# Row maxima of attention scores: six tiles folded in one instruction into a buffer of their own, and another order of banks in the first head

## The chip, the cores and the metric

One Trainium2 chip, 8 of its cores, each with one graph of the batch and the same program; no core talks to another. The metric is the device time of the slowest core in microseconds (us), the median over runs.

## The reference, cut to what matters

Four graph layers follow each other on a graph of 1024 nodes with 128 features and a dense 1024 x 1024 adjacency matrix that is mostly zero. Each normalises its input, applies a rectifier, and adds its result to x. Layer 0 is an aggregation with a two-layer network, layer 1 a normalised aggregation with one linear map. Layer 2, with which this document deals, is attention with 8 heads of 16 features:

```
q, k, v  = h @ W_q.T, h @ W_k.T, h @ W_v.T            (split into 8 heads of 16)
scores   = q k^T / sqrt(16) + adj * W_e[head]
scores   = where(adj, scores, -inf)
attn     = softmax(scores, axis=-1)
x        = x + (attn @ v, heads joined) @ W_o.T
```

Layer 3 is graph attention with 4 heads, whose additive scores are mixed with a softmax of adj.

## The kernel before, in words

Everything stays in SBUF; the node axis is cut into T = 8 row tiles of P = 128. PSUM is four units U[0] to U[3] of 1024 float32 each (two banks), so the four units are all of it. The program writes the order of every engine by hand, and semaphores join the engines. Each use of a unit is entered ahead in a table (`use(unit, key)`), in order: TensorE may write a unit when the entry before it has been read (`wait_free`), and readers wait until it is full (`wait_full`). The order of entries of one unit is thus the order in which it changes hands.

**The max stage**, between the projections of layer 2 and its scores. For a softmax along rows each row needs a shift at least as large as its greatest score. For every head h and row tile t, TensorE multiplies q and k of the head in bfloat16 (L873, two matmuls of 512 columns). For tiles 0 and 1 (DIRECT = 2) VectorE reads the unit itself and adds the mask and takes the maximum in one instruction (`direct_max`, L1253). For tiles 2 to 7 TensorE adds the mask by an identity matmul (L878), ScalarE copies the tile in bfloat16 into `folds` (L511 from L608), which lies in the ring of score tiles, with one set of six tiles for even heads and one for odd ones, and VectorE reduces the copy by halves: `fold(h, step)` at L1234. Steps 0 and 1 take three tiles each and halve 1024 columns to 512; steps 2 to 4 take all six and halve to 256, 128 and 64 columns, all in place (L1245); step 5 is a reduction (L1243) of 64 columns into `mx`. Each fold counts on the semaphore `folded`, in the order of the list `fold_order`. A fold that reads what the one before has written waits for it by that semaphore.

TensorE's order of tiles (`max_order`) is 0, 2, 1, 3, 4, 5, 6, 7 in head 0 and 0, 2, 3, 4, 1, 5, 6, 7 in the others. `MAX_UNITS` gives the unit of each of them: before, 2 and 1 for the first two and then 2, 1, 0, 3 in turn, so that in head 0 tile 4 is in unit 0 and tile 5 in unit 3, and in later heads both direct tiles are in unit 0. In head 0 the bfloat16 parts of k and q are taken out between the tiles: `k_bits(k)` of VectorE (L1224) and `q_bits(k)` of ScalarE (L591) read units 0 and 3, and the subtraction of a part (`take_out`, L834) writes them again. After head 5 the shifts of heads 0 to 3 are transposed into unit 2 (`turn_shifts(0)`, L853), copied out by ScalarE (`shift_row`, L552) after its six tiles of head 5, and sent through DRAM into the row of `qs` that adds them to the scores. The same is done for heads 4 to 7 after the last fold, through unit 3.

VectorE's order in head h (loop at L1265): direct 0; steps 1 and 2 of head h - 1; direct 1; step 0 of head h; steps 3, 4 and 5 of head h - 1. In head 0, copies of key parts, a reciprocal and the mask of tile 7 (L1202) stand at the places of the folds. `shifts_of(0)` (L1260 to L1263) follows in head 4, `shifts_of(1)` after the last head. ScalarE waits, before it copies the tiles of head h, until step 5 of head h - 2 is done (L605), as they share a buffer.

**The score stage** begins at once after `shifts_of(1)`: VectorE adds the weighted bias to each score tile (L1302, 64 of them), ScalarE takes the exponential (L620), TensorE multiplies with v (L889). POOL makes the biases `pm` from adjacency columns, with `m0` as scratch (L450 to L456): the first ahead of the max stage, the second once the last shift is written. The last stage, with the matmuls at L1024, is layer 3.

**Buffers that the diff moves.** `m0` is POOL's scratch and later a weight; `tmpT` holds a transposed aggregate in layers 0 and 1, the turned output after the scores and a row of decays in layer 3; `xin` holds the input of the kernel until layer 1 and a scratch in layer 3. Each is 1024 float32 wide.

Of the kernel before, what the change touches and what calls it, by code (L numbers as in the profile page):

```python
# [8 lines left out]
BF16 = mybir.dt.bfloat16  # L9
I32 = mybir.dt.int32  # L10
ALU = mybir.AluOpType
ACT = mybir.ActivationFunctionType
AX = mybir.AxisListType

P = 128
# [9 lines left out]
def graph_layers(nc, x_in, adj_rows, adj_cols, small_in, early_in, late_in, turned_in, out, scratch, shifts, rho_row, sizes):  # L25

    _, T, D = x_in.shape
    N = T * P
    C1, H, H3 = sizes["hidden"] // P, sizes["heads"], sizes["gat_heads"]
    HD = D // H  # L30
    HALF = 512
# [18 lines left out]
    def use(unit, *key):  # L50
        uses[key] = (unit, count[unit])
        count[unit] += 1
# [15 lines left out]
    use(3, "q", 1)  # L68

    DIRECT = 2  # L70
    MAX_UNITS = [2, 1] + [[2, 1, 0, 3][n % 4] for n in range(H * T - 2)]

    def max_order(h):
        return [0, 2, 3, 4, 1, 5, 6, 7] if h else [0, 2, 1, 3, 4, 5, 6, 7]

    for h in range(H):
        for i, t in enumerate(max_order(h)):
            use(MAX_UNITS[h * T + i], "max", h, t)
            if (h, i) == (0, 3):
# [3 lines left out]
            use(2, "maxT", 0)  # L83
    use(3, "maxT", 1)

    FOLDS = 6
    fold_order = []
    for h in range(H):
        fold_order += [(h - 1, 1), (h - 1, 2), (h, 0), (h - 1, 3), (h - 1, 4), (h - 1, 5)] if h else [(h, 0)]
    fold_order += [(H - 1, step) for step in range(1, FOLDS)]  # L90
    use(2, "v")
    use(2, "pv", 0)
    use(3, "pv", 1)
# [31 lines left out]
    with ExitStack() as ctx:  # L125
        def sb(name, shape, dt=F32):
            return ctx.enter_context(nc.sbuf_tensor(name, shape, dt))

        def sem(name):
            return ctx.enter_context(nc.semaphore(name))  # L130
# [45 lines left out]
        adjT = sb("adjT", [P, T, N])  # L176
        pm = sb("pm", [P, 2 * 2 * N])
        hb = pm[:, :].rearrange("p (t c) -> p t c", t=T)
        m0 = sb("m0", [P, N])
        w3a = m0[:, 0:H3 * P]  # L180
        stacks = sb("stacks", [P, 2 * H * N], BF16)
        qs = stacks[:, 0:H * N].rearrange("p (h n) -> p h n", h=H)
# [16 lines left out]
        folds = flat.bitcast(BF16).rearrange("p (s k n) -> p s k n", s=2, k=RING)  # L199
        misc = sb("misc", [P, 3 * N])  # L200
        parts = misc[:, :].bitcast(BF16).rearrange("p (s k n) -> p s k n", s=2, k=PARTS)
        va = sb("va", [P, T, H, 32])
        xin = sb("xin", [P, T, P])
        x = sb("x", [P, T, P])
        hN = sb("hN", [P, T, P])
        hT = sb("hT", [P, N])
        tmpT = sb("tmpT", [P, N])
        caT = sb("caT", [P, N])
        amT = caT
        rho = [misc[:, k * N:(k + 1) * N] for k in range(3)] + [tmpT[:, :]]  # L210
# [6 lines left out]
        mx = sb("mx", [P, H, T])  # L217
# [49 lines left out]
        folded = sem("folded")  # L267
# [14 lines left out]
        pm_ready = sem("pm_ready")  # L282
# [38 lines left out]
        def wait_read(eng, *key):  # L321

            u, n = uses[key]
            eng.wait_ge(free[u], n + 2)

        def wait_fold(eng, h, step):
            eng.wait_ge(folded, fold_order.index((h, step)) + 1)

        def apart(eng):
            eng.sem_inc(passed, 1)  # L330
# [171 lines left out]
        def _(act):  # L502
# [6 lines left out]
            def to_sbuf(dst, *key):  # L509
                u = wait_full(act, *key)  # L510
                freed(nc.scalar.activation(dst, u[:, :], ACT.Copy), *key)  # L511
# [77 lines left out]
            def q_bits(k):  # L589
                u = wait_full(act, "q", k)  # L590
                nc.scalar.activation(parts[:, 0, k, :], u[:, :], ACT.Copy, scale=SCALE).then_inc(q_part, 1)  # L591
                act.wait_ge(q_part, k + 1)
                act.sem_inc(free[uses[("q", k)][0]], 1)
# [8 lines left out]

            for h in range(H):
                if h >= 2:
                    wait_fold(act, h - 2, FOLDS - 1)  # L605
                for n, t in enumerate(max_order(h)):
                    if t >= DIRECT:
                        to_sbuf(folds[:, h % 2, t - DIRECT, :], "max", h, t)  # L608
                    if h == 0 and n in (1, 3):
                        q_bits(n // 2 + 1)  # L610
                if h == 5:
                    shift_row(0)
# [3 lines left out]
            for b, (j, g) in enumerate(BLOCKS):  # L616
                for h4 in range(HG):
                    n = b * HG + h4
# [75 lines left out]
            h = H3 - 1  # L694
            elu_exp(h - 1)
            act.wait_ge(elu_done, h)
            for k, part in enumerate(ACC_PARTS):
                c = slice(part[0] * P, (part[-1] + 1) * P)
# [354 lines left out]
        def _(dve):  # L1053
            V = nc.vector
            steps = [0]

            def own(ins):

                steps[0] += 1
                ins.then_inc(own_dve, 1)  # L1060
                dve.wait_ge(own_dve, steps[0])
# [169 lines left out]
            k_bits(0)  # L1231


            def fold(h, step):  # L1234
                width = HALF >> max(step - 1, 0)
                if step < 2:
                    wait_read(dve, "max", h, DIRECT + 3 * step + 2)
                    f = folds[:, h % 2, 3 * step:3 * step + 3, :]
                else:
                    wait_fold(dve, h, step - 1)  # L1240
                    f = folds[:, h % 2, 0:T - DIRECT, :]
                if step == FOLDS - 1:
                    ins = V.tensor_reduce(mx[:, h, DIRECT:T], f[:, :, 0:2 * width], AX.X, ALU.max)  # L1243
                else:
                    ins = V.tensor_tensor(f[:, :, 0:width], f[:, :, 0:width], f[:, :, width:2 * width], ALU.max)  # L1245
                ins.then_inc(folded, 1)

            def direct_max(h, t):
# [5 lines left out]
                                             mx[:, h, t:t + 1]), "max", h, t)  # L1254

            def shifts_of(c):
                wait_fold(dve, 4 * c + 3, FOLDS - 1)
                wait_read(dve, "max", 4 * c + 3, DIRECT - 1)
                g = slice(4 * c, 4 * c + 4)
                own(V.tensor_tensor(mneg[:, g, :], wpos[:, g].unsqueeze(2).to_broadcast([P, 4, T]),  # L1260
                                    amax.unsqueeze(1).to_broadcast([P, 4, T]), ALU.mult))
                own(V.tensor_tensor(mneg[:, g, :], mneg[:, g, :], mx[:, g, :], ALU.add))
                V.tensor_scalar(mneg[:, g, :], mneg[:, g, :], -1.0, None, ALU.mult).then_inc(mneg_ready, 1)  # L1263

            for h in range(H):  # L1265
                direct_max(h, 0)
                if h:
                    fold(h - 1, 1)
                    fold(h - 1, 2)
                else:  # L1270
                    k_bits(1)
                direct_max(h, 1)
                if h == 0:
                    k_bits(2)
                    dve.wait_ge(adj_sum, T)
                    V.reciprocal(re, esum)
                    mask(7)
                fold(h, 0)
                if h:
                    fold(h - 1, 3)  # L1280
                    fold(h - 1, 4)
                    fold(h - 1, 5)
                if h == 4:
                    shifts_of(0)
            for step in range(1, FOLDS):
                fold(H - 1, step)
            shifts_of(1)

# [6 lines left out]
            for b, (j, g) in enumerate(BLOCKS):  # L1295
                dve.wait_ge(pm_ready, j + 1)
                for h in range(HG * g, HG * g + HG):
                    n = b * HG + h % HG
                    u = wait_full(dve, "score", j, h)
                    if n >= len(score_tiles):  # L1300
                        dve.wait_ge(tile_used, n - len(score_tiles) + 1)
                    ins = V.scalar_tensor_tensor(score_tile(n), pm[:, bass.ds(sign[h] + (j % 2) * 2 * N, N)],  # L1302
                                                 wabs[:, h:h + 1], u[:, :], ALU.mult, ALU.add)
# [10 lines left out]
            for k in range(NH):  # L1314
# [3 lines left out]
                for g in range(2):  # L1318
                    ins = V.tensor_tensor(hN[:, k * HT:(k + 1) * HT, g * 4 * HD:(g + 1) * 4 * HD].rearrange("p t (h d) -> p t h d", h=4),
                                          o4[:, g, :, :, 0:HD], rden[:, g, :, :].unsqueeze(3).to_broadcast([P, HT, 4, HD]), ALU.mult)  # L1320
# [90 lines left out]
            for h in range(H3):  # L1411
                for j in range(T):
                    n = h * T + j
# [13 lines left out]
                    if h and j == 3:  # L1427
                        dve.wait_ge(tile_used, W0 + h * T)
                        for part in ACC_PARTS:
                            ins = invert(h - 1, part)  # L1430
# [3 lines left out]
            h = H3 - 1  # L1434
# [69 lines left out]
```

## Time and profile before

| | us |
|---|---|
| median of 3 runs | 311.38 |
| lowest and highest run | 310.27, 312.28 |
| the profiled execution, its own time | 311.45 |
| span of its slowest core (core 7) | 309.6 |
| spans of all cores | 305.8 to 309.6 |

The profile is one execution, shown on its slowest core. Its span is from the first to the last instruction; the execution's own time holds what lies around it too. A row of the timeline gives the start and the duration in us, the engine, the line, the operation, what it writes and reads, how many instructions are merged in the row, and in brackets the engine's idle time before it with what ended it. The start of an instruction can lie a little before the end of the one before it on the same engine. The end of a matmul is modelled.

### The profile page before, as it was taken

What the parts mean: (1) busy time and instruction counts of PE and PEld (TensorE: products, weight loads), DVE (VectorE), ACT (ScalarE), POOL (GpSimd) and SP (SyncE); (2) the same over time, 40 slices, a digit from 0 to 9 for tenths busy, and PEclk for the clock granted to TensorE, in tenths of its full rate; (3) what the DMA queues carried; (4) which work ended last, traced back from release to release, by engine and by line L of the source; (5) the groups of instructions that cost most, each with busy time, mean ns of one, the idle gap of its engine ahead of it and who ended that gap; (6) DMA issues with size and microseconds to landing.
All of it is one profiled execution on the core that took longest, in us unless ns stands there. A gap on an engine that the chain in (4) does not pass through costs nothing.

```text
span 309.6 us, 4350 instructions; the slowest of 8 cores (305.8 to 309.6 us)
## 1 busy us (share of the span) xinstructions
PE 282.1 (91%) x1582; PEld 156.4 (51%) x1582; DVE 256.4 (83%) x425; ACT 224.3 (72%) x271; POOL 128.5 (42%) x75
## 2 busy tenths in 40 slices
PE   5899999898999899798899989978999999999992
PEld 4355646733443344621111111136643779999992
DVE  1725799886999999999999999977345969999985
ACT  1664748757998887588888888857669766979612
POOL 1591289630000000699988889991760000000000
PEclk9599999999999999999999999999999999999999
DMA  6999600003799500000000000000005200000001
GB/s 159 322 313 347 211 0 0 3 10 130 161 134 135 72 4 0 2 4 0 0 0 3 0 0 2 1 0 0 2 2 185 88 0 2 0 3 0 2 0 68
DMA packets 7096, 18.32 MB, mean 59 GB/s; under 512 B 914, under 2 KB 1458, under 8 KB 7074
## 3 DMA queue, kind: packets, MB, share of 16 engines
q1 hardware_dynamic: 7076, 18.06, 22.6%
q8 instruction: 12, 0.20, 0.3%
q14 instruction: 8, 0.07, 0.1%
HBM read 15.70 MB, written 2.13 MB: 58 GB/s over the span
## 4 chain that ended last, share of the span: by engine, by line
DVE 41%; PE 40%; issue 11%; ACT 4%; DMA 2%; POOL 1%; DVEq 0%; POOLq 0%
PE U L1024 18%; DVE ring L1302 11%; DVE ring L1245 7%; DVE U L1253 6%; PE U L738 5%; DVE adjN L1302 5%; DVE stat L1137 3%; PE U L972 3%; PE U L715 3%; PE U L1020 2%; ACT adjT L632 2%; DMA xin<-x_tiles 2%; POOL stat L431 1%; DVE st L1070 1%; PE U L873 1%
## 5 line engine op out<-in xcount | busy, mean ns | idle before, releaser
L1024 PEld LDWEIGHTS U<-stacks,ring 128*128 128x128 f32 x512 | 57.6, 192 | 1.4 <-issue 1.4
L1024 PE MATMUL U<-stacks,ring 128*128 128x129 f32 x512 | 57.7, 275 | 0.0
L1302 DVE SCALAR_TENSOR_TENSOR ring<-pm,col,U 128x1024 f32<-128x1024 f32 x44 | 53.1, 1274 | 0.2 <-issue 0.2
L450 POOL TENSOR_SCALAR m<-adjT 128x1024 f32<-128x1024 f32 x8 | 29.1, 3633 | 54.4 <-DVE mneg L1263 53.2
L620 ACT ACTIVATE ring<-ring 128x1024 f32<-128x1024 f32 x44 | 46.5, 1057 | 6.8 <-DVE ring L1302 1.6
L511 ACT ACTIVATE ring<-U 128x1024 bf16<-128x1024 f32 x48 | 45.5, 1028 | 7.5 <-PE U L878 3.6
L715 PE MATMUL U<-stacks 97*128 97x512 bf16 x128 | 38.7, 384 | 8.9 <-DVE ring L1302 5.5
L873 PE MATMUL U<-adjN,misc 128*128 128x512 bf16 x128 | 35.5, 379 | 2.6 <-DVEq L1226 1.5
L738 PE MATMUL U<-adjT,hN 128*128 128x512 f32 x64 | 32.6, 647 | 3.6 <-ACT hN L506 3.6
L715 PEld LDWEIGHTS U<-stacks 97*128 97x128 bf16 x128 | 7.4, 97 | 48.5 <-DVE ring L1302 30.8
L1245 DVE TENSOR_TENSOR ring<-ring 128x1536 bf16<-128x1536 bf16 (+2 forms) x40 | 29.6, 755 | 1.9 <-ACT ring L511 1.3
L878 PE MATMUL U<-adjN,identB 128*128 128x512 bf16 x96 | 28.5, 379 | 0.0
L1302 DVE SCALAR_TENSOR_TENSOR adjN<-pm,col,U 128x1024 f32<-128x1024 f32 x20 | 24.3, 1273 | 0.0
L889 PE MATMUL U<-ring,va 128*32 128x512 f32 x176 | 23.2, 604 | 0.0
L620 ACT ACTIVATE adjN<-adjN 128x1024 f32<-128x1024 f32 x20 | 21.1, 1057 | 2.7 <-DVE adjN L1302 0.3
L873 PEld LDWEIGHTS U<-adjN,misc 128*128 128x128 bf16 x128 | 11.7, 98 | 19.6 <-DVE mx L1253 3.2
L431 POOL TENSOR_TENSOR stat<-stat,col 128x2 f32<-128x2 f32 (+1 forms) x11 | 9.7, 879 | 26.7 <-DVE stat L1076 26.7
L455 POOL TENSOR_TENSOR pm<-m,adjT 128x1024 f32<-128x1024 f32 x8 | 19.0, 2379 | 4.0 <-DVEq L1292 3.6
L738 PEld LDWEIGHTS U<-adjT,hN 128*128 128x128 f32 x64 | 12.3, 208 | 15.6 <-issue 14.9
L1421 DVE SCALAR_TENSOR_TENSOR ring<-stacks,td,adjT 128x1024 f32<-128x1024 f32 x16 | 19.8, 1276 | 0.0
L456 POOL TENSOR_TENSOR pm<-m,adjT 128x1024 f32<-128x1024 f32 x8 | 19.1, 2383 | 0.0
L488 POOL TENSOR_TENSOR adjT<-adjT,caT 128x1024 f32<-128x1024 f32 x8 | 18.7, 2385 | 0.1
(185 smaller groups left out, 456.6 us busy)
## 6 DMA issues: line engine op xcount, KB each, us to landing
adjT<-adj_cols SPq DMA_DIRECT2D x8, 512.0 KB, 10.6
adjN<-adj_rows SPq DMA_DIRECT2D x8, 512.0 KB, 18.2
stacks<-scratch_qk_parts SPq DMA_DIRECT2D x12, 256.0 KB, 13.0
scratch_qk_parts<-misc SPq DMA_DIRECT2D x2, 768.0 KB, 5.3
misc<-scratch_rho SPq DMA_DIRECT2D x3, 512.0 KB, 4.8
late_sb<-late SPq DMA_DIRECT2D x1, 900.0 KB, 20.5
xin<-x_tiles SPq DMA_DIRECT2D x2, 256.0 KB, 6.1
tmpT<-scratch_rho SPq DMA_DIRECT2D x1, 512.0 KB, 5.7
```

Source lines behind the costliest of these rows:

```text
L450: nc.gpsimd.tensor_scalar(m0[:, :], adjT[:, j, :], 0.0, MASKED, ALU.is_equal, ALU.mult).then_inc(m0_ready, 1)
L511: freed(nc.scalar.activation(dst, u[:, :], ACT.Copy), *key)
L620: nc.scalar.activation(score_tile(n), score_tile(n), ACT.Exp).then_inc(weights, 1)
L715: last = pe.matmul(half(u, i), lhsT, half(rhs, i), start=True, stop=True)
L738: last = pe.matmul(half(u, k), hN[:, m, :], half(adjT[:, m, :], k), start=(m == 0), stop=(m == T - 1 and k == 0), skip_group_check=True)
L873: last = pe.matmul(half(u, i), parts[:, 0, 0, t * P:(t + 1) * P], half(kh[h], i), start=True, stop=t < DIRECT)
L878: last = pe.matmul(half(u, i), identB[:, :], half(maskN[t], i), start=False, stop=True)
L889: last = pe.matmul(pv[32 * h4:32 * h4 + 32, k * HALF:(k + 1) * HALF], va[:, j, HG * g + h4, :], half(score_tile(b * HG + h4), k), start=(j ...
L1024: return pe.matmul(acc_of(h, t), ring[:, j, t * P:(t + 1) * P], vals[:, j, h, :], start=(j == 0 and t in (0, 3, 6)), stop=(j == T - 1), sk ...
L1245: ins = V.tensor_tensor(f[:, :, 0:width], f[:, :, 0:width], f[:, :, width:2 * width], ALU.max)
L1302: ins = V.scalar_tensor_tensor(score_tile(n), pm[:, bass.ds(sign[h] + (j % 2) * 2 * N, N)], wabs[:, h:h + 1], u[:, :], ALU.mult, ALU.add)
L1421: V.scalar_tensor_tensor(ring[:, j, :], rd[n % RD], td[:, j, h:h + 1], adjT[:, j, :], ALU.max, ALU.mult).then_inc(mixed, 1)
```

## The change

Six row tiles of a head are now halved in one instruction, out of `folds` into a buffer of their own, `halved`, where the later folds work. `halved` lies over `m0` and the first half of `tmpT`, for which these two and `xin` become one tensor. In VectorE's order the first fold of head h - 1 stands between the two direct maxima of head h, and all later ones after direct 1; only head 0 keeps two instructions of three tiles, the first after its direct 1. ScalarE waits for the first fold of head h - 2 only. VectorE waits once for POOL's first bias, as that writes `m0`. `MAX_UNITS` gets two more entries ahead of its turn: in head 0 tile 4 goes to unit 2, tile 5 to unit 1, tile 6 to unit 0 and tile 7 to unit 3; in later heads the direct tiles go to unit 2. The table's entries for the transposed shifts, v, and the scores stay.

```diff
-    MAX_UNITS = [2, 1] + [[2, 1, 0, 3][n % 4] for n in range(H * T - 2)]
+    MAX_UNITS = [2, 1, 2, 1] + [[2, 1, 0, 3][n % 4] for n in range(H * T - 4)]
...
-    FOLDS = 6
-    fold_order = []
-    for h in range(H):
-        fold_order += [(h - 1, 1), (h - 1, 2), (h, 0), (h - 1, 3), (h - 1, 4), (h - 1, 5)] if h else [(h, 0)]
-    fold_order += [(H - 1, step) for step in range(1, FOLDS)]
+    LAST_FOLD = 5
+    fold_order = [(step, h) for h in range(H) for step in ("head", 2, 3, 4, LAST_FOLD)]
...
-        m0 = sb("m0", [P, N])
+        three = sb("three", [P, 3 * N])
+        m0, tmpT = three[:, 0:N], three[:, N:2 * N]
+        xin = three[:, 2 * N:3 * N].rearrange("p (t d) -> p t d", t=T)
+        halved = three[:, 0:(T - DIRECT) * N // 4].bitcast(BF16).rearrange("p (k n) -> p k n", k=T - DIRECT)
...
-                    wait_fold(act, h - 2, FOLDS - 1)
+                    wait_fold(act, "head", h - 2)
...
+            def fold_head(h, a, b):
+                wait_read(dve, "max", h, b - 1)
+                if h:
+                    wait_fold(dve, LAST_FOLD, h - 1)
+                k = slice(a - DIRECT, b - DIRECT)
+                f = folds[:, h % 2, k, :]
+                ins = V.tensor_tensor(halved[:, k, :], f[:, :, 0:HALF], f[:, :, HALF:N], ALU.max)
+                if b == T:
+                    ins.then_inc(folded, 1)
+
             def fold(h, step):
-                width = HALF >> max(step - 1, 0)
-                if step < 2:
-                    wait_read(dve, "max", h, DIRECT + 3 * step + 2)
-                    f = folds[:, h % 2, 3 * step:3 * step + 3, :]
+                wait_fold(dve, "head" if step == 2 else step - 1, h)
+                width = N >> step
+                if step == LAST_FOLD:
+                    ins = V.tensor_reduce(mx[:, h, DIRECT:T], halved[:, :, 0:2 * width], AX.X, ALU.max)
                 else:
-                    wait_fold(dve, h, step - 1)
-                    f = folds[:, h % 2, 0:T - DIRECT, :]
-                if step == FOLDS - 1:
-                    ins = V.tensor_reduce(mx[:, h, DIRECT:T], f[:, :, 0:2 * width], AX.X, ALU.max)
-                else:
-                    ins = V.tensor_tensor(f[:, :, 0:width], f[:, :, 0:width], f[:, :, width:2 * width], ALU.max)
+                    ins = V.tensor_tensor(halved[:, :, 0:width], halved[:, :, 0:width], halved[:, :, width:2 * width], ALU.max)
                 ins.then_inc(folded, 1)
...
+            dve.wait_ge(pm_ready, 1)
             for h in range(H):
                 direct_max(h, 0)
                 if h:
-                    fold(h - 1, 1)
-                    fold(h - 1, 2)
+                    fold_head(h - 1, DIRECT if h > 1 else 5, T)
                 else:
                     k_bits(1)
                 direct_max(h, 1)
                 if h == 0:
...
-                fold(h, 0)
-                if h:
-                    fold(h - 1, 3)
-                    fold(h - 1, 4)
-                    fold(h - 1, 5)
+                    fold_head(0, DIRECT, 5)
+                else:
+                    for step in range(2, LAST_FOLD + 1):
+                        fold(h - 1, step)
                 if h == 4:
                     shifts_of(0)
-            for step in range(1, FOLDS):
+            fold_head(H - 1, DIRECT, T)
+            for step in range(2, LAST_FOLD + 1):
                 fold(H - 1, step)
```

## Rows read from the trace of the kernel before

**Rows 1.** The page: the chain that ended last, by engine and by line.

```profile
DVE 41%; PE 40%; issue 11%; ACT 4%; DMA 2%; POOL 1%; DVEq 0%; POOLq 0%
PE U L1024 18%; DVE ring L1302 11%; DVE ring L1245 7%; DVE U L1253 6%; PE U L738 5%; DVE adjN L1302 5%; DVE stat L1137 3%; PE U L972 3%; PE U L715 3%; PE U L1020 2%; ACT adjT L632 2%; DMA xin<-x_tiles 2%; POOL stat L431 1%; DVE st L1070 1%; PE U L873 1%
```

**Rows 2.** Busy time by windows, all engines: max stage, score stage.

```profile
core 7: us, PE busy (x) PEld busy (x) DVE busy (x) ACT busy (x) POOL busy (x), PEclk, DMA share, GB/s
72.00:126.50 54.50, 51.72 (x251) 24.44 (x251) 50.88 (x84) 44.59 (x48) 0.52 (x1) 1.00 0.54 88
126.50:203.50 77.00, 68.15 (x389) 15.20 (x389) 76.64 (x66) 67.02 (x65) 71.60 (x27) 1.00 0.01 1
```

**Rows 3.** Timeline of VectorE, head 3, single instructions.

```profile
89.27 1.22 DVE L1253 CUSTOM_DVE_ANT_0 U<-U,mask 128x1024 f32<-128x1024 f32 x1
90.41 0.95 DVE L1245 TENSOR_TENSOR ring<-ring 128x1536 bf16<-128x1536 bf16 x1
91.40 0.96 DVE L1245 TENSOR_TENSOR ring<-ring 128x1536 bf16<-128x1536 bf16 x1
92.27 1.23 DVE L1253 CUSTOM_DVE_ANT_0 U<-U,adjN 128x1024 f32<-128x1024 f32 x1
...
94.28 0.55 DVE L1245 TENSOR_TENSOR ring<-ring 128x768 bf16<-128x768 bf16 x1
94.87 0.36 DVE L1245 TENSOR_TENSOR ring<-ring 128x384 bf16<-128x384 bf16 x1
```

**Rows 4.** Timeline of VectorE, heads 0 to 2.

```profile
69.58 1.23 DVE L1253 CUSTOM_DVE_ANT_0 U<-U,adjN 128x1024 f32<-128x1024 f32 x1 [0.33 <-DVE misc L1224]
...
72.22 0.69 DVE L1202 TENSOR_SCALAR adjN<-adjN 128x1024 bf16<-128x1024 f32 x1
74.20 0.96 DVE L1245 TENSOR_TENSOR ring<-ring 128x1536 bf16<-128x1536 bf16 x1 [1.29 <-ACT ring L511]
76.31 1.23 DVE L1253 CUSTOM_DVE_ANT_0 U<-U,mask 128x1024 f32<-128x1024 f32 x1 [1.16 <-PE U L873]
...
82.80 1.22 DVE L1253 CUSTOM_DVE_ANT_0 U<-U,mask 128x1024 f32<-128x1024 f32 x1
```

**Rows 5.** Timeline of TensorE: tile 4 of head 0, first tiles of heads 1, 2.

```profile
72.07 0.60 PE L873 MATMUL U<-adjN,misc 128*128 128x512 bf16 x2 [1.50 <-DVEq L1226]
...
75.53 0.59 PE L873 MATMUL U<-adjN,misc 128*128 128x512 bf16 x2
...
81.57 0.59 PE L873 MATMUL U<-adjN,misc 128*128 128x512 bf16 x2
```

**Rows 6.** Timelines of POOL (first bias) and ScalarE (heads 0 and 3).

```profile
21.36 2.35 POOL L456 TENSOR_TENSOR pm<-m,adjT 128x1024 f32<-128x1024 f32 x1
...
69.74 1.02 ACT L511 ACTIVATE ring<-U 128x1024 bf16<-128x1024 f32 x1 [0.26 <-PE U L878]
...
73.14 6.74 ACT L511 ACTIVATE ring<-U 128x1024 bf16<-128x1024 f32 x7 [1.46 <-PE U L878]
...
89.39 5.61 ACT L511 ACTIVATE ring<-U 128x1024 bf16<-128x1024 f32 x6 [0.44 <-DVE mx L1243]
```

**Rows 7.** Timelines around head 6: TensorE, ScalarE, VectorE.

```profile
107.61 1.03 ACT L511 ACTIVATE ring<-U 128x1024 bf16<-128x1024 f32 x1
108.02 0.38 PE L873 MATMUL U<-adjN,misc 128*128 128x512 bf16 x1
108.51 0.26 ACT L552 ACTIVATE mrow<-U 32x128 bf16<-32x128 f32 x1
109.40 1.22 DVE L1253 CUSTOM_DVE_ANT_0 U<-U,mask 128x1024 f32<-128x1024 f32 x1
```

**Rows 8.** Timelines around the stage's end: VectorE and TensorE.

```profile
122.33 0.95 DVE L1245 TENSOR_TENSOR ring<-ring 128x1536 bf16<-128x1536 bf16 x1
123.87 2.17 PE L761 MATMUL U<-ident 128*128 128x128 f32 x18
126.54 1.28 DVE L1302 SCALAR_TENSOR_TENSOR ring<-pm,col,U 128x1024 f32<-128x1024 f32 x1
126.62 0.27 PE L853 MATMUL U<-ident,mneg 128*32 128x128 f32 x1 [0.57 <-issue]
```

More of the change, by code:

```diff
@@ L202, in graph_layers @@
         va = sb("va", [P, T, H, 32])
-        xin = sb("xin", [P, T, P])
         x = sb("x", [P, T, P])
@@ L206, in graph_layers @@
         hT = sb("hT", [P, N])
-        tmpT = sb("tmpT", [P, N])
         caT = sb("caT", [P, N])
@@ L324, in wait_read, with wait_fold @@
             eng.wait_ge(free[u], n + 2)
-        def wait_fold(eng, h, step):
-            eng.wait_ge(folded, fold_order.index((h, step)) + 1)
+        def wait_fold(eng, step, i):
+            eng.wait_ge(folded, fold_order.index((step, i)) + 1)
         def apart(eng):
@@ L1256, in shifts_of @@
             def shifts_of(c):
-                wait_fold(dve, 4 * c + 3, FOLDS - 1)
+                wait_fold(dve, LAST_FOLD, 4 * c + 3)
                 wait_read(dve, "max", 4 * c + 3, DIRECT - 1)
```

## The prediction

> **What bounds the kernel now.** I read the chain of waits by line first [rows 1]: it passes from VectorE (41% of the span) to TensorE (40%); the folds (L1245) and the direct maxima (L1253) of the max stage hold 7% and 6% of it. So the stage that the diff touches is on the path. The view by windows [rows 2] says how tight it is: in 72 to 126.5 us VectorE is busy 50.88 of 54.5 us, TensorE 51.72, ScalarE 44.59, at a granted clock of 1.00. Two engines are almost equally full, so a gain on one can be eaten by the other. After it, to 203.5, VectorE is full (76.64 of 77), and its first instruction there, score 0 at 126.54 [rows 8], starts as soon as the last shift is written. What VectorE saves before 126.54 is therefore passed on whole, and what it loses too; the number to work out is that start.
>
> The timeline of VectorE for one steady head [rows 3] gives the prices, as distances from start to start. Direct maximum to the next instruction 1.14. Fold of three tiles, waiting for nothing young, 0.87 (91.40 to 92.27); the same with the next one waiting for its result 0.99 (90.41 to 91.40); half as many elements, waited for, 0.59 (94.28 to 94.87). 768 elements more cost 0.40, so 1536 elements cost 0.80, and an instruction costs 0.07 beside its elements when nobody waits for it and 0.19 when the next one does. A head is 1.14 + 0.99 + 0.87 + 1.14 + 0.87 + 1.46 (folds 3, 4 and reduction, unchanged) = 6.47, which is also 82.80 to 89.27 [rows 3, 4].
>
> TensorE's own pace is 75.53 to 81.57 = 6.04 a head [rows 5]: 0.43 for each of the two direct tiles and 0.86 for each of the six others. A direct tile that TensorE begins is read by VectorE 0.78 later (75.53 to 76.31) [rows 4, 5], a tile with a mask by ScalarE 1.07 later (72.07 to 73.14) [rows 5, 6].
>
> **Part 1, the bank order of head 0.** Now tile 4 goes to unit 0, which the third key part holds until VectorE has copied it: TensorE waits 1.50 and starts at 72.07 [rows 5]. After, tile 4 goes to unit 2, last read by the direct maximum of tile 1: 69.58 + 1.23 = 70.81 [rows 4], and with 0.12 of signalling (which I take from 71.95, the copy's end, to 72.07) it starts at 70.93. Tile 5 takes unit 1, read out by 70.76 (69.74 + 1.02) [rows 6]. Tiles 6 and 7 now use units 0 and 3, wanted at 72.65 and 73.51, free by 72.07; the last mask is written at 72.91 [rows 4]. So all of TensorE runs 1.14 earlier, head 1's first tile begins at 74.39 and VectorE reads it near 75.15 instead of 76.31. The fold of tiles 2 to 4, which waited 1.29 for ScalarE [rows 4], now starts near 73.1 and still fits ahead. Bounds: 0 (something else holds tile 4) to 1.16.
>
> **Part 2, the split of head 1.** VectorE does direct 0, the second half fold of head 0 (0.87), direct 1; fold 0 of head 1 is no longer there. It could read direct 1 at 75.15 + 1.14 + 0.87 = 77.16, but in TensorE's order this is the fifth tile: it is ready 0.43 + 3 x 0.86 = 3.01 after the first, at 78.16. VectorE waits 1.0. Then 1.14 + 0.99 + 1.46 = 3.59 brings head 2 at 81.75, against 82.80 before: 1.05 early. TensorE has that tile ready at 81.2, so it doesn't bind.
>
> **Part 3, one fold of six tiles in heads 2 to 7.** Two instructions of 0.99 and 0.87 and the third of 0.87 become one of 3072 elements (2 x 0.80 + 0.07 = 1.67) and one of 1536 (0.99). Head: 1.14 + 1.67 + 1.14 + 0.99 + 1.46 = 6.40, 0.07 less. Six heads: 0.4. Bounds: 0 (a price per element that hides no overhead) to 0.19 a head, the overhead when waited for, or 1.1. I take 0.07: before, fold 1 was waited for and folds 2 and 0 were not; now the six-tile fold is not (a direct maximum follows it) and fold 2 is, so only an instruction that nobody waited for is gone. The Trainium skill, "VectorE: DVE Perf Modes", in its errata section, measures a fixed term of about 150 cycles, 0.156 us at its clock of 0.96 GHz, for each instruction; its rules for authors say to minimize the count. By that estimate six heads would bring 0.9 and the stage 0.5 more than I say. The rows speak against it: the next instruction starts at 91.40 + 0.87 = 92.27, before the 0.96 of the earlier one is over [rows 3].
>
> ScalarE no longer waits for the reduction of two heads before (0.44 at 89.39 [rows 6], and the like in four more heads), only for the six-tile fold, long done by then. That is worth nothing by itself: ScalarE needs 5.61 a head against 6.40. The wait for POOL's first bias at the loop's start costs nothing, it is written at 23.71 [rows 6]. The buffer's new place (over the mask scratch and part of a transposed tile) meets no transfer and nothing of POOL until the last shift.
>
> **Part 4, head 5 to head 6.** The directs of a head now share unit 2 with the transposed shifts. Before, head 6's first tile had unit 0 and started at 108.02, before ScalarE copied the shifts out at 108.51 [rows 7]. After, it must wait for that copy. Call S the start of head 5's direct 0. TensorE starts direct 1 at S + 1.23 + 0.12, ends tile 7 at + 0.43 + 2.59 = S + 4.37; ScalarE reads it from 4.58 (0.21 after its end), the shifts' copy starts 0.90 after that (107.61 to 108.51 [rows 7]) and takes 0.26, to S + 5.74; head 6's first tile starts at 5.79 and is readable at S + 6.57, against S + 6.40 that VectorE wants: 0.17 late. Its direct 1 comes 3.01 later, at 9.58, against 6.57 + 1.14 + 1.67 = 9.38: another 0.20. Together 0.4 lost. In head 7 TensorE is again ahead. Bounds 0 to 0.9 (all of the shift from 108.02 to 108.77 + 0.1, were there no slack; the slack before was 109.40 - 108.02 - 0.78 = 0.6).
>
> **Part 5, the end.** After the last head's reduction at 122.33 VectorE still had fold 1 (0.99) and the rest; now it has the fold of six tiles with a waiting successor, 1.60 + 0.19 = 1.79: 0.8 later. It is the work that head 1 was spared. TensorE has projections and filler to 126.04 and sat idle 0.57 [rows 8]; the filler moves ahead with ScalarE's reads, so it stays ahead of the shifts.
>
> **Sum:** -1.05 (parts 1, 2) - 0.42 + 0.37 + 0.80 = -0.3: score 0 near 126.2. The profiled execution took 311.45 with a span of 309.6; it becomes 311.15. It stands 0.07 above the median of the three runs, 311.38, so I predict **311.1 us**. A measurement of this kernel tells about 1% from no change; this is 0.1%.
>
> **Rivals.**
> A, the end costs and the start does not pay: slower. The deferred fold (0.8) and the unit shared with the shifts (0.37) are sure, the early start hangs on tile 4 alone. If it stays at 72.07, because a bank or mask I don't see holds it, all of VectorE is 1.15 later: +0.85, 312.2. It decides when tile 4 gains less than 0.85. For it: both engines are full [rows 2], and TensorE stood at exactly this place. Against: the releaser named is the key copy, and the new units are free 1.2 earlier. 0.18.
> B, the fold into another buffer loses the packed rate, all else as said: 1.60 more for each of seven instructions, some 11 us: 322. For it: no two-tensor operation of the trace writes a buffer apart from its inputs at 16 bits. Against: shapes, type and rows are the same, and three-tile folds move 1536 elements in 0.80 [rows 3]. The Trainium skill, "Vector Engine (DVE) Microarchitecture Reference", section 5.1, asks of the packed mode only 16-bit types and unit steps of sources and destination, which the new form keeps. Decides at 2 us lost in total. 0.04.
> C, VectorE never waits for TensorE. Its own instructions from 75.15 on are 5.60 for head 1, six of 6.40, 0.71 for the first shifts (82.80 to 122.33 is six heads and 0.71 [rows 4, 8]), and 4.21 + 0.80 to the end: 124.9, 1.7 earlier, 309.7. It would need TensorE faster than 6.04 in head 1 or tiles farther ahead; rows 5 speak against. A part of it (no loss at head 6) gives 310.7. 0.11.
>
> **Chances.** Forecast 0.65, A 0.18, C 0.11, B 0.04, the rest 0.02 for what I don't see. The range takes A and C in and leaves B out; with the 2 us between the lowest and the highest run shown beside the median it is 309.8 to 312.5. Faster by over 1% (under 308.3) would need more than all of C: 0.04. Slower by over 1% (over 314.5) is B and half of the rest: 0.05. Same 0.91.
>
> **What would show it.** Right: tile 4 of head 0 about 1.1 earlier; a wait of about 1 us of VectorE for TensorE before direct 1 of head 1; a fold of 3072 elements lasting 1.75 with the next start 1.67 later; heads of 6.40; TensorE waiting for ScalarE's copy of the shifts at head 6, with two short waits of VectorE; score 0 some 0.3 earlier. Wrong: a six-tile fold above 2 us, heads under 6.3, no wait in head 1, or a change of the score stage's or the last stage's length, which I hold unchanged.

## The result, and the profile after

The changed kernel takes 312.69 us at the median of 20 runs, the kernel before 311.06 beside it. The ratio is 1.0051, with a 95% interval of 1.0035 to 1.0068: 0.5% slower. Forecast were 311.1 and a range of 309.8 to 312.5. By the prediction's bound of 1% this is no change, but it is a loss of 1.6 us where a gain of 0.3 was worked out. The ratios leave out the few executions in the chip's slower state (here the one of 329.70 us), in which the cores of a die take longer whatever the kernel. The profile is of one execution, which took 314.08 us, 1.4 above the median.

The page after, two of its lines: TensorE's granted clock in tenths over 40 equal slices of the span (7.8 us each), and the chain by engine.

```profile
PEclk9599999999999999689999999999999999999999
PE 42%; DVE 39%; issue 11%; ACT 4%; DMA 2%; POOL 1%; DVEq 0%; POOLq 0%
```

The same clock line of the page before:

```profile
PEclk9599999999999999999999999999999999999999
```

The 17th and 18th slices, from 125 to 141 us, read 6 and 8; the 2nd (5) is lowered in the kernel before too, these two only after. That is the start of the score stage. The chain's share has moved from VectorE to TensorE against [rows 1]. Windows of core 7 after, cut at score 0 (126.88) and at the end of the score stage:

```profile
core 7: us, PE busy (x) PEld busy (x) DVE busy (x) ACT busy (x) POOL busy (x), PEclk, DMA share, GB/s
126.90:134.90 8.00, 6.96 (x28) 5.40 (x29) 5.83 (x5) 4.50 (x5) 7.74 (x3) 0.57 0.01 3
134.90:206.20 71.30, 63.69 (x363) 11.95 (x361) 71.08 (x61) 62.61 (x60) 63.89 (x25) 1.00 0.00 1
```

The same view before, the first eight microseconds of the stage, from 126.50:

```profile
126.50:134.50 8.00, 6.68 (x44) 4.18 (x45) 7.77 (x8) 5.95 (x7) 7.68 (x3) 1.00 0.01 3
```

TensorE is as busy as before but gets 28 matmuls done for 44, at a mean clock of 0.57; VectorE is busy 5.83 us for 7.77. After 134.90 the clock is 1.00 again and VectorE is full. VectorE's timeline after shows where the time was won and lost:

```profile
73.26 0.96 DVE L1238 TENSOR_TENSOR three<-ring 128x1536 bf16<-128x1536 bf16 x1 [0.16 <-ACT ring L509]
75.38 1.23 DVE L1256 CUSTOM_DVE_ANT_0 U<-U,mask 128x1024 f32<-128x1024 f32 x1 [1.16 <-PE U L871]
...
78.40 1.23 DVE L1256 CUSTOM_DVE_ANT_0 U<-U,adjN 128x1024 f32<-128x1024 f32 x1 [0.92 <-PE U L871]
...
81.99 1.22 DVE L1256 CUSTOM_DVE_ANT_0 U<-U,mask 128x1024 f32<-128x1024 f32 x1
...
83.13 1.75 DVE L1238 TENSOR_TENSOR three<-ring 128x3072 bf16<-128x3072 bf16 x1
84.81 1.22 DVE L1256 CUSTOM_DVE_ANT_0 U<-U,adjN 128x1024 f32<-128x1024 f32 x1
...
88.39 1.22 DVE L1256 CUSTOM_DVE_ANT_0 U<-U,mask 128x1024 f32<-128x1024 f32 x1
...
101.91 1.23 DVE L1256 CUSTOM_DVE_ANT_0 U<-U,mask 128x1024 f32<-128x1024 f32 x1
...
108.67 1.23 DVE L1256 CUSTOM_DVE_ANT_0 U<-U,mask 128x1024 f32<-128x1024 f32 x1 [0.27 <-PE U L871]
...
111.69 1.23 DVE L1256 CUSTOM_DVE_ANT_0 U<-U,adjN 128x1024 f32<-128x1024 f32 x1
...
121.20 0.55 DVE L1246 TENSOR_REDUCE mx<-three 128x6 f32<-128x384 bf16 x1
121.87 1.76 DVE L1238 TENSOR_TENSOR three<-ring 128x3072 bf16<-128x3072 bf16 x1
...
126.88 3.79 DVE L1305 SCALAR_TENSOR_TENSOR ring<-pm,col,U 128x1024 f32<-128x1024 f32 x3
131.51 1.28 DVE L1305 SCALAR_TENSOR_TENSOR ring<-pm,col,U 128x1024 f32<-128x1024 f32 x1 [0.85 <-PE U L713]
134.08 5.03 DVE L1305 SCALAR_TENSOR_TENSOR ring<-pm,col,U 128x1024 f32<-128x1024 f32 x4 [1.28 <-PE U L713]
```

The only wait of VectorE in these first microseconds of the stage before:

```profile
131.60 4.89 DVE L1302 SCALAR_TENSOR_TENSOR ring<-pm,col,U 128x1024 f32<-128x1024 f32 x4 [0.20 <-issue]
```

Against [rows 3, 4] one sees the earlier start of head 1, the new wait of 0.92 before its direct 1, the head of 6.40 (81.99 to 88.39), the wait at head 6, and the two waits for TensorE at 131.51 and 134.08, 2.13 us together, which the score stage before didn't have. From the first direct maximum (67.09) to score 0 it is 59.79 us, before 59.65 (66.89 to 126.54). ScalarE's copy of the shifts ahead of head 6, and TensorE's timeline there and from the filler on:

```profile
107.49 0.26 ACT L550 ACTIVATE mrow<-U 32x128 bf16<-32x128 f32 x1
107.89 1.02 PE L871 MATMUL U<-adjN,misc 128*128 128x512 bf16 x4 [1.33 <-ACT mrow L550]
...
123.17 2.17 PE L759 MATMUL U<-ident 128*128 128x128 f32 x18
126.96 0.27 PE L851 MATMUL U<-ident,mneg 128*32 128x128 f32 x1 [1.61 <-issue]
128.21 1.03 PE L713 MATMUL U<-stacks 97*128 97x512 bf16 x2 [0.99 <-DVE ring L1305]
129.04 1.49 PE L759 MATMUL U<-ident 128*128 128x128 f32 x6
```

The filler ends at 125.34, 0.70 earlier than before, and the last transposition comes 0.34 later. TensorE idles 1.61 us, works 0.27, idles 0.99: against 0.57 and 0.27 in [rows 8] and the 0.99 of the next row of the kernel before:

```profile
127.88 0.60 PE L715 MATMUL U<-stacks 97*128 97x512 bf16 x2 [0.99 <-DVE ring L1302]
```

The same pair of matmuls then takes 1.03 after (128.21), and six filler matmuls take 1.49 where they take 0.83 at full clock (the row at 127.39 of the first experiment, below): the lower of the two levels, 1.2 GHz.

The stages of all eight cores, read from VectorE's first direct maximum, score 0, and the copy behind the last score, in the one profiled execution of each kernel; "idle" is TensorE's idle time ahead of the last transposition; "fell" counts the cores with a clock under 1.00 in the 8 us from score 0. "Mean span" is over all eight cores and all executions that the ratio uses, less the same of the kernel before measured beside it (for the changed kernel, beside the first experiments). The experiments are in the same table, each with its ratio to the kernel before.

| kernel | max stage | score stage | idle | fell | mean span | ratio (interval) |
|---|---|---|---|---|---|---|
| before | 59.65 | 76.8 to 76.9 | 0.57 | 0 | | |
| after | 59.80 | 76.9 to 79.2 | 1.62 | 7 | +1.13 | 1.0051 (1.0035 to 1.0068) |
| e1_after_filler15 | 59.80 | 76.8 to 76.9 | 0.28 | 0 | +0.18 | 1.0030 (1.0013 to 1.0047) |
| e10_after_filler15_again | 59.80 | 76.8 to 76.9 | 0.28 | 0 | +0.11 | 1.0016 (0.9998 to 1.0034) |
| e2_before_filler4 | 59.65 | 76.8 to 79.2 | 1.68 | 4 | +0.89 | 1.0057 (1.0029 to 1.0084) |
| e3_banks_only | 58.83 | 76.8 to 76.9 | 0.56 | 0 | -0.87 | 0.9984 (0.9968 to 1.0000) |
| e11_banks_only_again | 58.83 | 76.8 to 78.0 | 0.56 | 1 | -1.05 | 0.9953 (0.9935 to 0.9971) |
| e4_folds_only | 60.36 | 76.8 to 78.2 | 1.52 | 6 | +1.54 | 1.0048 (1.0030 to 1.0066) |
| e5_shifts_unit0_filler15 | 59.22 | 76.8 to 78.0 | 0.59 | 1 | -0.58 | 1.0002 (0.9982 to 1.0022) |
| e6_banks_shifts_unit0 | 58.51 | 76.8 to 78.2 | 0.98 | 6 | -0.68 | 1.0000 (0.9977 to 1.0024) |
| e7_all_heads_filled | 58.86 | 76.7 to 78.0 | 0.81 | 2 | -0.39 | 1.0021 (1.0002 to 1.0040) |
| e8_before_moved_buffers | 59.65 | 76.8 to 76.9 | 0.57 | 0 | +0.02 | 1.0000 (0.9981 to 1.0019) |
| e9_banks_unit0_filler12 | 58.51 | 76.8 to 76.9 | 0.31 | 0 | -1.42 | 0.9947 (0.9929 to 0.9966) |

The max stage is the same on all cores of a kernel to 0.04 us. In every kernel the core whose clock held has a score stage of 76.7 to 76.9, one whose clock fell 78.0 to 79.2. The last stage is 106.1 to 106.8 throughout. In the profiled execution after, the score stage grew by 1.43 us on the mean of its eight cores; with the 0.15 of the max stage that makes 1.58. Over all executions the mean span grew by 1.13, the median time by 1.63.

A ratio is not the quotient of the two medians in the text and can differ from it by about 0.001. Two more things move it, and the stages don't show them. The part of the kernel ahead of the max stage takes 62.7 to 67.5 us from core to core in these profiles, before and after alike; on the cores where the clock fell in it (a mean of 0.974 or 0.949 for 1.00) it takes 65.1 to 67.5, on all others but one 62.7 to 65.1. The median time is that of the slowest core, so it also hangs on which core this befalls, while the mean span does so less (0.18 and 0.11, and -0.87 and -1.05, for the two kernels measured twice). And the execution's own time exceeds the longest span by 1.74 to 1.86 us in each of these executions of the kernels with 4, 9 or 12 filler calls at the place described below, but by 1.74 to 3.68, 2.13 on the mean, with 15, and 1.96 on the mean with 14. The changed kernel and the first experiment differ in nothing else, so the longer filler brings these 0.3 us, outside the first and last instruction; why stays open.

### The profile page after: what moved, and what is told of

The parts are those of the page before. It is cut to its first block, busy times and chain, and to the rows that moved or that the text cites. A ratio compares the mean times of both kernels' runs of the same rounds, so it can differ in the third digit from the quotient of the medians.

```text
span 312.3 us, 4351 instructions; the slowest of 8 cores (307.8 to 312.3 us)
## 1 busy us (share of the span) xinstructions
PE 284.5 (91%) x1582; PEld 158.9 (51%) x1582; DVE 256.4 (82%) x418; ACT 224.6 (72%) x271; POOL 128.4 (41%) x75
## 3 DMA queue, kind: packets, MB, share of 16 engines
HBM read 15.70 MB, written 2.13 MB: 57 GB/s over the span
## 4 chain that ended last, share of the span: by engine, by line
PE 42%; DVE 39%; issue 11%; ACT 4%; DMA 2%; POOL 1%; DVEq 0%; POOLq 0%
PE U L1022 18%; DVE ring L1305 11%; PE U L736 5%; DVE adjN L1305 5%; DVE three L1248 4%; DVE U L1256 3%; PE U L713 3%; DVE stat L1135 3%; PE U L970 3%; PE U L1018 2%; DVE three L1238 2%; ACT adjT L630 2%; PE U L871 2%; DMA three<-x_tiles 2%; PE U L759 1%
## 5 line engine op out<-in xcount | busy, mean ns | idle before, releaser
L448 POOL TENSOR_SCALAR three<-adjT 128x1024 f32<-128x1024 f32 x8 | 29.1, 3633 | 54.6 <-DVE mneg L1266 53.4
L713 PE MATMUL U<-stacks 97*128 97x512 bf16 x128 | 39.9, 395 | 8.3 <-DVE ring L1305 5.2
L453 POOL TENSOR_TENSOR pm<-three,adjT 128x1024 f32<-128x1024 f32 x8 | 19.0, 2374 | 6.3 <-DVEq L1295 6.2
L759 PE MATMUL U<-ident 128*128 128x128 f32 x120 | 18.3, 312 | 1.6 <-POOL ident L422 1.6
L759 PEld LDWEIGHTS U<-ident 128*128 128x128 f32 x120 | 18.0, 229 | 2.9 <-POOL ident L422 1.6
L454 POOL TENSOR_TENSOR pm<-three,adjT 128x1024 f32<-128x1024 f32 x8 | 19.0, 2378 | 0.0
```

What stands on the lines that cost most here:

```text
L448: nc.gpsimd.tensor_scalar(m0[:, :], adjT[:, j, :], 0.0, MASKED, ALU.is_equal, ALU.mult).then_inc(m0_ready, 1)
L713: last = pe.matmul(half(u, i), lhsT, half(rhs, i), start=True, stop=True)
L759: pe.matmul(U[3][:, 0:P], ident[:, :], ident[:, :], start=True, stop=True)
```

## The experiments

**More filler in the changed kernel.**

```diff
-    WARM = (11, 2, 14, 8, 4, 9, 3)
+    WARM = (11, 2, 14, 8, 4, 15, 3)
```

> The changed kernel with 15 filler calls in place of 9 ahead of the last transposition of the shifts. Theory (TensorE's clock falls to its lower level because TensorE idles 1.6 us before and 1.0 us after that transposition): the clock stays at 1.00 on all cores from score 0 on, the score stage is 76.8 to 76.9 us on every core again in place of 78.0 to 79.2, the max stage stays 59.8, and the kernel takes the time of before plus 0.15 us, 311.2. Rival (the moved buffers or the banks slow the score stage, the clock only follows): score stage still above 78, time about 312.7.

TensorE's timeline of core 7 at the place where the changed kernel idled, and then its window of the 8 us behind it (the last three numbers are clock, DMA share and GB/s):

```profile
121.91 3.51 PE L759 MATMUL U<-ident 128*128 128x128 f32 x30
125.69 0.27 PE L851 MATMUL U<-ident,mneg 128*32 128x128 f32 x1 [0.28 <-issue]
126.95 0.61 PE L713 MATMUL U<-stacks 97*128 97x512 bf16 x2 [0.98 <-DVE ring L1305]
127.39 0.83 PE L759 MATMUL U<-ident 128*128 128x128 f32 x6
```

```profile
125.60:133.60 8.00, 6.68 (x44) 4.18 (x45) 7.77 (x7) 5.96 (x7) 7.70 (x3) 1.00 0.01 3
```

Six calls more, each two matmuls, and nothing else: 44 matmuls in 8 us again, a clock of 1.00 on all cores, the score stage back at 76.8. The theory holds and the rival falls. The time, though, came out 0.30% above before where 0.05% was expected, so it was measured again.

> The same kernel as e1_after_filler15, to see whether its 0.30% above before is its own. By the stages of its profile it should lie 0.15 to 0.2 us above before, ratio 1.0006. If it shows 1.003 again, something outside the two stages costs 0.7 us.

1.0016 this time, stages the same to a few hundredths. The stages explain 0.0005 of it, which the second interval holds and the first doesn't. The mean spans agree with the stages, 0.18 and 0.11 above before. Most of the rest lies outside the spans: the own time exceeds the longest one by 2.15 and 2.11 us on the mean, 1.80 before, which is 0.001 of the time. That accounts for the second ratio and for about half of the first; the rest of the first stays open, though its longest spans, 0.43 above before, rose by more than the mean span.

**Less filler in the kernel before.** The same line, with 4 in place of 9 and nothing of the change.

> The kernel before with 4 filler calls in place of 9 at the same place, nothing of the change in it. Theory: TensorE idles 0.57 + 5 x 0.24 = 1.8 us ahead of the transposition, the clock falls on most cores, the score stage grows from 76.8 to 78 or 79, the kernel takes 312.3 to 313. Rival (the clock does not hang on this filler): no change, 311.1.

Core 5, where it fell longest: TensorE's timeline, then its window of the 8 us from the transposition:

```profile
120.19 1.06 PE L761 MATMUL U<-ident 128*128 128x128 f32 x8
122.93 0.27 PE L853 MATMUL U<-ident,mneg 128*32 128x128 f32 x1 [1.69 <-issue]
124.19 1.03 PE L715 MATMUL U<-stacks 97*128 97x512 bf16 x2 [0.99 <-DVE ring L1302]
```

```profile
122.90:130.90 8.00, 6.97 (x28) 5.42 (x29) 5.83 (x5) 4.49 (x5) 7.76 (x3) 0.57 0.01 3
```

The old kernel with an idle time like that of the new one loses as much, 1.0057. The row of the window is nearly that of the changed kernel. So the clock's fall needs nothing of the change but the idle time. It fell on four cores, not on most.

**The banks alone.** The line of `MAX_UNITS` from the change, folds and buffers of before.

> The kernel before with the order of banks of the change alone, folds as before. Theory: head 1's direct tile 1.15 us earlier, VectorE has the third fold of head 1 to do where the changed kernel waits 0.9, and only 0.1 is lost at head 6; max stage 59.65 - 1.0 = 58.6 us. TensorE then idles about 1.0 us ahead of the last transposition, between the 0.57 of before and the 1.6 of after: if the clock holds, 310.1, if it falls, 311.3 to 312. Rival (the early start is worth nothing): max stage 59.6, 311.1.

Core 0: head 1's two directs come at 73.61 and 76.64 with no wait before the second, since fold 2 of head 0 fills the gap; head 6 comes 6.77 after head 5, where an undisturbed head takes 6.47, so it is 0.30 late:

```profile
73.61 1.23 DVE L1253 CUSTOM_DVE_ANT_0 U<-U,mask 128x1024 f32<-128x1024 f32 x1 [1.16 <-PE U L873]
...
76.64 1.23 DVE L1253 CUSTOM_DVE_ANT_0 U<-U,adjN 128x1024 f32<-128x1024 f32 x1
...
100.22 1.23 DVE L1253 CUSTOM_DVE_ANT_0 U<-U,mask 128x1024 f32<-128x1024 f32 x1
...
106.99 1.23 DVE L1253 CUSTOM_DVE_ANT_0 U<-U,mask 128x1024 f32<-128x1024 f32 x1 [0.21 <-PE U L873]
```

The max stage is 0.82 shorter, not 1.0, and the idle time is 0.56, not 1.0: TensorE lost 1.27 us at head 6 to the copy of the shifts, which put its filler later. The clock held on all cores. The ratio is 0.9984, and 0.9953 when it was measured again:

> The same kernel as e3_banks_only, beside e9_banks_unit0_filler12 on one chip. By its stages 0.8 us below before: ratio 0.9974, as the first time 0.9984 with an interval that reached 1.0. e9_banks_unit0_filler12 should lie 0.3 us below it.

The second ratio is below the 0.9974 expected, which its interval (to 0.9971) just leaves out, and this time the clock fell on one core. The mean spans, 0.87 and 1.05 below before, lie closer together than the ratios and near the 0.82 of the stage. e9_banks_unit0_filler12 came out only 0.10 below it (309.14 and 309.24), not 0.3; by mean spans it is 0.37. So the ratios alone don't tell these two kernels apart.

**The folds alone.** The changed kernel with the old line of `MAX_UNITS`.

> The changed kernel with the old order of banks, so the folds alone. Theory: head 1 0.1 longer, six heads 0.07 shorter each, the end 0.8 + 0.2 longer, no wait at head 6: max stage 59.65 + 0.7 = 60.3 us, TensorE idles 1.5 us or more ahead of the last transposition, the clock falls, score stage 78 to 79, time 312.9 to 314. Rival (the unit that the directs share with the shifts is what costs): max stage 59.4, clock at 1.00, 310.9.

Core 0's direct 1 of head 1 waits here too:

```profile
77.92 1.23 DVE L1256 CUSTOM_DVE_ANT_0 U<-U,adjN 128x1024 f32<-128x1024 f32 x1 [0.92 <-PE U L871]
```

The max stage grows by 0.71 as expected, and the clock falls on six cores with an idle time of 1.52. The time was less than expected, 312.16; in its profile no core lost the full 2.4 us. The folds are thus the costly half of the change twice: they lengthen the stage, and they open TensorE's gap at its end. Alone the banks bring -0.82 and the folds +0.71, together +0.15 and not -0.11: with shorter heads VectorE meets the coupling at head 6 harder (0.57 lost there after, 0.30 with the banks alone).

**The shifts in another unit.** In the kernel of the first experiment, and in that of the banks alone:

```diff
-            use(2, "maxT", 0)
+            use(0, "maxT", 0)
```

> The changed kernel with 15 filler calls and the transposed shifts of heads 0 to 3 in unit 0, not in the unit of the direct tiles. Theory: TensorE no longer waits 1.3 us for ScalarE's copy of the shifts at head 6, VectorE's two waits there (0.27 and 0.2 us) go, max stage 59.8 - 0.45 = 59.35 us, score stage 76.8, time 0.45 below that of e1_after_filler15. Rival (VectorE waits for something else at head 6): max stage still 59.8.

> The kernel before with the order of banks of the change and the transposed shifts in unit 0, folds as before. Theory: the wait of 0.2 us at head 6 of e3_banks_only goes, max stage 58.83 - 0.3 = 58.5 us, clock at 1.00, time 310.1 or a little less. Rival: no difference to e3_banks_only.

Core 0 of the first of the two, VectorE from head 5 to 6 and TensorE at the last transposition, and then TensorE at that place in the second:

```profile
99.51 1.23 DVE L1256 CUSTOM_DVE_ANT_0 U<-U,mask 128x1024 f32<-128x1024 f32 x1
...
105.92 1.22 DVE L1256 CUSTOM_DVE_ANT_0 U<-U,mask 128x1024 f32<-128x1024 f32 x1
...
108.73 1.23 DVE L1256 CUSTOM_DVE_ANT_0 U<-U,adjN 128x1024 f32<-128x1024 f32 x1
...
124.00 0.27 PE L851 MATMUL U<-ident,mneg 128*32 128x128 f32 x1 [0.59 <-issue]
```

```profile
124.21 0.27 PE L853 MATMUL U<-ident,mneg 128*32 128x128 f32 x1 [0.98 <-issue]
```

Head 5 to head 6 is 6.41, direct to direct 2.81: both waits are gone, and 0.58 us with them (59.80 to 59.22), 0.13 more than expected. With the banks alone the gain is 0.32 (58.83 to 58.51). But TensorE's wait had been a filler of its own kind: without it the idle time grows by 0.3 to 0.4, and in e6_banks_shifts_unit0 six cores fell at 0.98. Its ratio is 1.0000: of a stage 1.14 us shorter than before nothing is left in the time of the slowest core, and 0.68 in the mean span.

**Everything filled.** The changed kernel with 14 filler calls, the shifts in unit 0, fold 2 of head 0 moved ahead of direct 1, and the two halves of head 1 apart:

```diff
-    WARM = (11, 2, 14, 8, 4, 9, 3)
+    WARM = (11, 2, 14, 8, 4, 14, 3)
...
-            use(2, "maxT", 0)
+            use(0, "maxT", 0)
...
-                    fold_head(h - 1, DIRECT if h > 1 else 5, T)
+                    fold_head(h - 1, DIRECT if h > 2 else 5, T)
+                    if h == 1:
+                        fold(0, 2)
...
-                    for step in range(2, LAST_FOLD + 1):
+                    for step in range(3 if h == 1 else 2, LAST_FOLD + 1):
                         fold(h - 1, step)
+                    if h == 1:
+                        fold_head(1, DIRECT, 5)
```

> The changed kernel with 14 filler calls, the shifts in unit 0, and VectorE's wait in head 1 filled: fold 2 of head 0 ahead of direct 1 of head 1, and tiles 2 to 4 of head 1 halved behind the other folds of head 0. Theory: D(2,0) 0.1 to 0.2 us later than in the changed kernel, but 0.8 less to do in head 2, none of the waits at head 6: max stage 58.3 us, TensorE idle 0.5 us ahead of the last transposition, clock at 1.00, score stage 76.8: 309.7 to 310. Rival (merging folds saves nothing that a schedule without it does not have): same as e6_banks_shifts_unit0.

This expectation failed by 0.56 us of the max stage. The idle time is 0.81, not 0.5, the clock fell on two cores, and the time is 311.82 us where 309.7 to 310 was expected. Core 0 in head 2:

```profile
78.23 0.96 DVE L1238 TENSOR_TENSOR three<-ring 128x1536 bf16<-128x1536 bf16 x1
79.10 1.23 DVE L1256 CUSTOM_DVE_ANT_0 U<-U,mask 128x1024 f32<-128x1024 f32 x1
...
81.48 1.23 DVE L1256 CUSTOM_DVE_ANT_0 U<-U,adjN 128x1024 f32<-128x1024 f32 x1 [0.28 <-PE U L871]
```

The half fold has to wait for the reduction ahead of it, and where VectorE has less to do in head 2 it meets TensorE's pace and waits 0.28. The rival won, and more: with the wide folds the stage is 58.86, with the old ones and the same banks 58.51.

**The moved buffers alone.** The kernel before with `m0`, `tmpT` and `xin` joined in `three` and the wait for `pm_ready` ahead of the loop.

> The kernel before with the scratch buffers joined in one tensor as in the change (all addresses behind them move) and the wait for POOL's first bias ahead of the loop; order, banks and folds as before. Theory: stages 59.65 and 76.8 us as before, with 0.07 for the extra wait ahead of the max stage, time 311.1. Rival (the addresses or the wait cost the 0.2% that e1_after_filler15 lies above the 0.05% expected): 311.5 or more.

Stages and time are those of before: 1.0000. The extra wait makes VectorE's wait before the first direct maximum 0.41 for 0.34, ahead of the stages; beyond that, the addresses and the wait cost nothing that shows.

**The banks and the shifts with more filler.** e6_banks_shifts_unit0 with 12 filler calls; the whole edit against the kernel before:

```diff
-    WARM = (11, 2, 14, 8, 4, 9, 3)
+    WARM = (11, 2, 14, 8, 4, 12, 3)
...
-    MAX_UNITS = [2, 1] + [[2, 1, 0, 3][n % 4] for n in range(H * T - 2)]
+    MAX_UNITS = [2, 1, 2, 1] + [[2, 1, 0, 3][n % 4] for n in range(H * T - 4)]
...
-            use(2, "maxT", 0)
+            use(0, "maxT", 0)
```

> e6_banks_shifts_unit0 with 12 filler calls in place of 9. Theory: TensorE idles 0.98 - 3 x 0.24 = 0.26 us ahead of the last transposition, the clock holds on all cores, max stage 58.5, score stage 76.8, 1.1 us less than before: 309.9 to 310.2, ratio 0.9965. Rival (the clock falls through the wait of 0.99 us behind the transposition whatever stands ahead of it): score stage 78 on most cores as in e6_banks_shifts_unit0, ratio 1.000.

Core 0, TensorE's timeline at the end of the filler, then its window of 8 us:

```profile
120.69 2.84 PE L761 MATMUL U<-ident 128*128 128x128 f32 x24
123.84 0.27 PE L853 MATMUL U<-ident,mneg 128*32 128x128 f32 x1 [0.31 <-issue]
```

```profile
123.70:131.70 8.00, 6.75 (x44) 4.25 (x45) 7.87 (x8) 6.02 (x7) 7.65 (x3) 1.00 0.01 3
```

All cores hold the clock, and the ratio is 0.9947: 309.14 against 311.16 us, less than before and after. From e6_banks_shifts_unit0 it differs by nothing but three filler calls. Its max stage is 1.14 us shorter and its mean span 1.42, where the medians are 2.0 apart and the ratio says 1.6. The rest is of the size by which two measurements of the same kernel differ here (0.9984 and 0.9953). The rival fell: the 0.99 us of idle time behind the transposition doesn't lower the clock by itself.

## Why the prediction was wrong, point by point

**The step that failed** is the last sentence of part 5: TensorE "sat idle 0.57 [rows 8]; the filler moves ahead with ScalarE's reads, so it stays ahead of the shifts". It does move ahead, by 0.70 us, and the transposition moves back. I read TensorE's earlier end as slack, and slack as free; it was 1.0 us more of idleness (1.61 for 0.57), and after it the clock fell from 2.4 to 1.2 GHz on seven of eight cores. e1_after_filler15 and e2_before_filler4 show from both sides that this idle time is the cause of the fall. No term of the sum and no rival had the clock, though the windows that I used carry a column for it and the kernel has filler for exactly this purpose. The score stage's length was put at no change, without a reason; in the profile it grew by 1.43 us on the mean. The changed profile shows the sign that the prediction named as proof against it.

**The other terms**, each against what it measured:

- Part 1: head 1 1.16 earlier. From the first direct maximum it is 8.29 us, before 9.42: 1.13. Right.
- Part 2: a wait of 1.0 before direct 1, head 2 1.05 earlier. 0.92, and 14.90 against 15.91: 1.01. Right.
- Part 3: six-tile fold 1.67 from start to start, head 6.40. 83.13 to 84.81 and 81.99 to 88.39. Right. The Trainium skill, "VectorE: DVE Perf Modes", in its section "The TRN2 errata — SBUF-src ops pay a fixed extra latency per instruction", gives a fixed term of about 150 cycles for an instruction; by it, 0.156 us less for the instruction removed, a head would be 6.31, an estimate. The trace doesn't agree with it where nobody waits for the instruction removed: heads took 6.40.
- Part 4: 0.37 lost at head 6, by the right mechanism. 108.67 - 101.91 = 6.76, less 6.40, and 3.02 less 2.81: 0.57. The term was 0.20 too small: ScalarE's copy began 5.58 after S (107.49), 0.1 later than worked out, and TensorE started 0.14 after its end (107.89), where I had put 0.05 against the 0.12 of part 1.
- Part 5: 0.80 later. 1.00: the last six-tile fold follows the reduction of head 6 at once and waits for it (121.20 to 121.87 is 0.67, not 0.47). In the loop a direct maximum stands between the two. That wait in the diff I had not listed.
- Sum of these: -1.01 - 0.42 + 0.57 + 1.00 = +0.14 for a forecast of -0.3. So the direction of the max stage was missed too, by two terms of 0.20. These alone would have left the time inside the range.

**The rivals.** A has the sign right for another reason: tile 4 did start early. B fell: 3072 elements take 1.75 us into another buffer, the packed rate. C fell with the 0.92 us of waiting. Its 309.7 lies 0.1 below the range, which was said to take it in.

## What to carry to other kernels

Where an engine's clock falls with idleness, a time at which it is done early is not free. Any edit that moves work between engines ahead of a serial hand-over changes the idle time there, and filler tuned for the old schedule must be counted anew: here three filler calls more took the clock's fall from six cores of eight to none, and the mean span from 0.68 to 1.42 us below that of before. The filler isn't free either: with 14 or 15 calls the time outside the spans was 0.16 to 0.35 us longer. And merging instructions only saves their overhead (0.07 us each here), while deferring them moves work: 0.87 us was taken out of a gap where it was free and put in at the end, where it was on the path.

## What the hardware showed that I had not expected

An idle time of 1.6 us, 0.27 us of work, and 1.0 us of idle time were enough to halve TensorE's clock, from 2.4 to 1.2 GHz, over most of the next 8 us on core 7 (mean 0.57). The idle time alone doesn't decide: with the same schedule on eight cores, in one profiled execution each, the clock fell on 7 at 1.62, on 4 at 1.68, on 6 at 1.52 and at 0.98, on 2 at 0.81, on one of 8 at 0.59, and with 0.56 or 0.57 on one of 32. Below that, 0.28 and 0.31, it fell on none of 24. The Trainium skill, in "TensorE: Matmul & The Clock Gate", section "What's actually happening", says that the lowered clock is the default and activity releases it, and that the monitor of it runs free and does not start with the kernel. The spread between cores of one kernel agrees with that. Whether it is where the monitor stood that differs between them, no run here shows.

A fall costs more or less by how long it lasts: 1.2 to 1.4 us on the cores whose mean clock was 0.79 over the 8 us, 2.4 on the three at 0.57. It costs because VectorE, which bounds the stage, then has to wait for TensorE: 0.85 us at 131.51 and 1.28 at 134.08 on core 7, where it had waited 0.20 before, and not for TensorE.
